# Cross-attention and a routed expert layer: the last group's routing moved between the first expert steps, and a gather ring of six tiles

### What is the reference?

```python
# x: 64 x 128 tokens of width 128; ctx: 64 x 77 x 96; all float32
x = x + xattn(layernorm(x), ctx)      # 16 heads of width 8, softmax over 77 keys
h = layernorm(x)                      # 8192 tokens
scores = sigmoid(h @ gate_w.T)        # 64 experts in 8 groups
# choose 4 groups by the sum of their two best (scores + bias), then the best 8 experts
w = chosen_scores / (sum + 1e-20) * 2.5
routed = sum_e w[:, e] * ((silu(h @ Wg[e].T) * (h @ Wu[e].T)) @ Wd[e].T)   # inner width 88
shared = (silu(h @ Sg.T) * (h @ Su.T)) @ Sd.T                              # inner width 176
out = x + routed + shared
```

### Which lines change?

- The last group's routing is taken out of the space between attention and the first expert step. Its parts are put between the expert steps on each engine: the choice of experts after step 0, the ranks after step 2, the rows in the page table after step 3, the second portion's table and the divisors after step 4. The last group's normalized rows, their transposes and logits come after the first page's rows are transposed.
- The ring of gather tiles has six tiles. The two new ones lie in the space of the scatters' row tiles, and the first gathers into them wait for the scatters.
- The sums stand at other steps: `BACK_STEP[n]` is 30 + ceil(2.3 (n + 1)) instead of 26 + (12 (n + 1) + 4) // 5.

```diff
-        rows = [sb(f"rows{i}", [P, G, D]) for i in range(ROWS_RING)]
+        rows_space = sb("rows_space", [P, ROWS_RING * G * D])
+        rows = [rows_space[:, i * G * D:(i + 1) * G * D].rearrange("p (u d) -> p u d", d=D) for i in range(ROWS_RING)]
-        back_ring = [... for space in (back_arena, route_space) for i in range(2)]
+        back_ring = [... for space in (back_arena, route_space, rows_space) for i in range(2)]
-        BACK_STEP = [24 + (12 * (n + 1) + 4) // 5 + 2 for n in range(NT)]
+        BACK_STEP = [30 + -(-23 * (n + 1) // 10) for n in range(NT)]
...
 GpSimd, gather(g, steps):
                 for u in range(G):
-                    wait(pool, d_fin, G * g + u - (G - 1))
+                    n = G * g + u
+                    b = n % BACK_RING
+                    if n < BACK_RING and b >= G:
+                        for r in (2 * (b - G), 2 * (b - G) + 1):
+                            pool.wait_ge(s_scat[r], 16 * G * K * NG // ROWS_RING)
+                    wait(pool, d_fin, n - (BACK_RING - 1))
...
 ScalarE:
             residual_out(NT - 1)
-            rows_normed(NG - 1)
-            normed2_out(NG - 1)
-            logits_out(NG - 1)
...
             rows_across(0)
+            rows_normed(NG - 1)
+            normed2_out(NG - 1)
+            logits_out(NG - 1)
             gate_out(0, 0)
...
 VectorE:
             route_groups(NG - 1)
-            route_masked(NG - 1)
-            route_top(NG - 1)
-            route_pages(NG - 1)
-            route_slots(NG - 1)
-            route_ended(NG - 1)
-            table(1)
-            route_sum(NG - 1)
-            drain()
-            (out_scale from score_sum)
...
             inner(0, 0)
             for j in range(STEPS):
                 expert_step(j)
+                if j == LAST_TOP:                    # 0
+                    route_masked(NG - 1)
+                    route_top(NG - 1)
+                if j == LAST_PLACES:                 # 3
+                    route_pages(NG - 1)
+                    route_slots(NG - 1)
+                if j == LAST_TABLE:                  # 4
+                    route_ended(NG - 1)
+                    table(1)
+                    route_sum(NG - 1)
+                    drain()
+                    out_scales()
...
 TensorE:
-            normed2_across(NG - 1)
-            logits(NG - 1)
-            ranks(NG - 1)
...
             pe.wait_ge(s_tab, 16)
-            pe.wait_ge(d_room, NG)
             pe.wait_ge(a_res, NT)
             turn(0, 0, 0)
+            normed2_across(NG - 1)
             gate_up(0)
+            logits(NG - 1)
...
                     expert_step(8 * i + q, ...)
+                    if isinstance(i, int) and 8 * i + q == LAST_RANKS:   # 2
+                        ranks(NG - 1)
...
             pe.wait_ge(s_tab, 32)
+            pe.wait_ge(d_room, NG)
```

More of the change, by code:

```diff
@@ L58 @@
 ROWS_RING = 4
+BACK_RING = 6
+LAST_TOP, LAST_PLACES, LAST_TABLE = 0, 3, 4
+LAST_RANKS = 2
 STEPS = BG
@@ L194, in moe_block @@
         t_exp_i = sb("t_exp_i", [P, TC], I32)
-        back_ring = [space[:, i * K * D:(i + 1) * K * D] for space in (back_arena, route_space) for i in range(2)]
+        back_ring = [space[:, i * K * D:(i + 1) * K * D]
+                     for space in (back_arena, route_space, rows_space) for i in range(2)]
         banks = ctx.enter_context(nc.psum_tensor("banks", [P, 8, 512], F32))
@@ L224, in moe_block @@
         s_yst = [sem(f"s_yst{r}") for r in range(RING)]
-        s_back = [sem(f"s_back{r}") for r in range(G)]
+        s_back = [sem(f"s_back{r}") for r in range(BACK_RING)]
         s_out = sem("s_out")
@@ L474, in gather @@
                 for u in range(G):
-                    wait(pool, d_fin, G * g + u - (G - 1))
+                    n = G * g + u
[4 more added lines that the diff above has]
+                    wait(pool, d_fin, n - (BACK_RING - 1))
                     for k in range(K):
                         nc.gpsimd.indirect_dma_start(
-                            out=back_ring[u][:, k * D:(k + 1) * D], out_offset=None, in_=expert_out[0:steps * G * P, :],
+                            out=back_ring[b][:, k * D:(k + 1) * D], out_offset=None, in_=expert_out[0:steps * G * P, :],
                             in_offset=bass.IndirectOffsetOnAxis(ap=slots[:, g, u, k:k + 1], axis=0)
-                        ).then_inc(s_back[u], 16)
+                        ).then_inc(s_back[b], 16)
             for g in range(NG):
@@ L1018, in _, with out_scales @@
             route_groups(NG - 1)
-            route_masked(NG - 1)
-            route_top(NG - 1)
-            route_pages(NG - 1)
-            route_slots(NG - 1)
-            route_ended(NG - 1)
-            table(1)
-            route_sum(NG - 1)
-            drain()
[L1028 to L1033, removed]
+            def out_scales():
+                v.tensor_scalar(out_scale[:, :], score_sum[:, :], 1e-20, None, ALU.add)
+                drain()
+                v.reciprocal(out_scale[:, :], out_scale[:, :])
+                drain()
+                v.tensor_scalar(out_scale[:, :], out_scale[:, :], ROUTED_SCALE, None, ALU.mult)
+                drain()
             h_v = b_h.rearrange("p (b u w) -> p b u w", b=2, u=2)
@@ L1052, in combine @@
             def combine(n):
-                dve.wait_ge(s_back[n % G], 16 * K * (n // G + 1))
-                part = back_ring[n % G]
+                dve.wait_ge(s_back[n % BACK_RING], 16 * K * (n // BACK_RING + 1))
+                part = back_ring[n % BACK_RING]
                 for half in (4, 2, 1):
@@ L1085, in _ @@
                 expert_step(j)
+                if j == LAST_TOP:
[8 more added lines that the diff above has]
+                    route_sum(NG - 1)
+                    drain()
+                    out_scales()
                 for n in range(NT):
```

### Where does the old version spend its time?

The page is one execution under the profiler, slowest core; times in us unless marked ns, Lnnn a source line. Parts: engine busy times, 40 slices in busy tenths (PEclk is TensorE's granted clock), DMA queues, the critical chain, the costliest instruction groups (busy, mean ns, idle before and its releaser), DMA issues.

```text
span 1470.9 us, 35378 instructions
## 1 busy us (share of the span) xinstructions
PE 1190.8 (81%) x12256; PEld 927.4 (63%) x12257; DVE 920.5 (63%) x2741; ACT 653.3 (44%) x1374; POOL 988.4 (67%) x1045
## 2 busy tenths in 40 slices
PE   6989988888888888828888888888888888888800
PEld 3656666666666666627767677677677677777700
DVE  5467777787777777864435555555555555555621
ACT  4656666666666655413433333333333333333300
POOL 1016677777777777777747777766676676667676
PEclk9999999999999999958999999999999999999955
DMA  9953333333333392125655666565666566566521
GB/s 309 243 138 118 115 121 121 122 121 121 121 121 121 125 280 66 60 89 146 188 161 169 177 175 180 167 177 166 168 180 169 162 181 171 155 175 184 155 81 54
DMA packets 244545, 222.69 MB, mean 151 GB/s; under 512 B 24811, under 2 KB 200288, under 8 KB 244064
## 3 DMA queue, kind: packets, MB, share of 16 engines
q1 hardware_dynamic: 200218, 145.20, 33.3%
q0 software_dynamic: 32768, 67.17, 16.3%
q10 hardware_dynamic: 11430, 8.67, 2.0%
HBM read 95.11 MB, written 125.83 MB: 150 GB/s over the span
## 4 chain that ended last, share of the span: by engine, by line
PE 34%; POOL 26%; DVE 15%; issue 13%; ACT 7%; DVEq 4%; DMA 1%; POOLq 0%; SPq 0%
POOL routed_rows L466 22%; PE banks L1300 11%; DVEq L702 4%; PE banks L1310 3%; PE banks L1320 3%; POOL route_space L477 3%; DVE arena L1042 2%; DVE arena L1040 2%; PE banks L1129 2%; ACT arena L659 2%; POOL arena L477 2%; ACT arena L653 2%; PE banks L1335 2%; PE banks L1329 2%; PE banks L1330 2%
## 5 line engine op out<-in xcount | busy, mean ns | idle before, releaser
L466 POOL DMA_INDIRECT routed_rows<-rows,slots x512 | 493.3, 963 | 252.8 <-issue 251.6
L477 POOL DMA_INDIRECT arena<-expert_out,slots x256 | 246.6, 963 | 118.8 <-issue 74.7
L477 POOL DMA_INDIRECT route_space<-expert_out,slots x256 | 243.7, 952 | 97.4 <-issue 74.5
L1300 PE MATMUL banks<-wall,arena 128*128 x1280 | 237.6, 329 | 45.5 <-issue 26.9
L1040 DVE TENSOR_TENSOR arena<-arena,banks 128x352 f32<-128x352 f32 x160 | 83.3, 521 | 296.5 <-ACT arena L659 292.4
L1300 PEld LDWEIGHTS banks<-wall,arena 128*128 128x128 f32 x1280 | 194.8, 192 | 85.1 <-issue 85.1
L554 ACT ACTIVATE arena<-banks 77x512 f32<-77x512 f32 x256 | 137.7, 587 | 181.9 <-PE banks L1149 175.8
L653 ACT ACTIVATE arena<-banks 128x512 f32<-128x512 f32 x160 | 95.5, 597 | 227.4 <-PE banks L1291 227.4
L1310 PE MATMUL banks<-wall,arena 88*128 x1280 | 172.3, 278 | 1.4 <-ACT arena L668 0.8
L1310 PEld LDWEIGHTS banks<-wall,arena 88*128 88x128 f32 x1280 | 162.5, 193 | 5.0 <-issue 4.2
L659 ACT ACTIVATE arena<-banks 128x356 f32<-128x356 f32 x160 | 74.7, 467 | 183.6 <-PE banks L1300 182.5
(11 more groups left out here) (168 smaller groups left out, 1722.9 us busy)
## 6 DMA issues: line engine op xcount, KB each, us to landing
routed_rows<-zeros SPq DMA_DIRECT2D x20, 2048.0 KB
arena<-routed_rows SPq DMA_DIRECT2D x160, 256.0 KB
expert_out<-arena SPq DMA_DIRECT2D x160, 256.0 KB
routed_rows<-rows,slots POOLq DMA_INDIRECT x512
normed_t<-xn_t ACTq DMA_DIRECT2D x16, 256.0 KB
arena<-normed_t SPq DMA_DIRECT2D x16, 256.0 KB
arena<-expert_out,slots POOLq DMA_INDIRECT x256
route_space<-expert_out,slots POOLq DMA_INDIRECT x256
```

Source lines behind the costliest of these rows:

```text
L466: nc.gpsimd.indirect_dma_start(out=routed_rows, out_offset=bass.IndirectOffsetOnAxis(ap=slots[:, g, u, k:k + 1], axis=0), in_=rows[r][:, u ...
L477: nc.gpsimd.indirect_dma_start(out=back_ring[u][:, k * D:(k + 1) * D], out_offset=None, in_=expert_out[0:steps * G * P, :], in_offset=bass ...
L1300: last = mm(banks[:, u // 2, (u % 2) * WGU:(u % 2 + 1) * WGU], b_xt[:, u * P:(u + 1) * P], wflat[:, bass.ds(ex[u], WST)][:, 0:WGU], start= ...
```

### How fast was the old version?

| | |
|---|---|
| time, median of 3 runs | 1471.94 us (1468.78 to 1472.21) |
| profiled execution: time, span | 1472.58 us, 1470.9 us |
| mean granted TensorE clock | 0.956 |
| TensorE busy | 1190.8 us (81%) |
| VectorE busy | 920.5 us (63%) |
| ScalarE busy | 653.3 us (44%) |
| GpSimd busy | 988.4 us (67%) |
| scatters (line 466), 512 | 493.3 us busy, 963 ns each |
| gathers (line 477), 512 | 490.3 us busy (246.6 and 243.7), 963 and 952 ns each |
| first gather starts | 773.8 us |
| first gather of the thirteenth group starts | 1299.47 us, after 4.52 us of waiting for a store of expert results |

### What was predicted before the run?

GpSimd was taken to set the end, by its scatters before step 24 and its result gathers after step 136. 1471.9 - 4.7 = 1467.2 us, with a little lost around the wait at 761 us: 1468 us, range 1462 to 1474.

### Did it help?

The kernel needs nearly the same time, 0.42% less.

The changed kernel takes 1467.12 us (median of 6 runs, 1464.36 to 1468.25) beside 1472.08 us for the kernel before (6 runs): ratio 0.9958, 95% interval 0.9941 to 0.9974, so 0.3 to 0.6% faster.

The account below looks back on a forecast made before the run.

Parts of the forecast that it names:

- the places of the sums: VectorE's sums among the expert steps: their new places hardly change the number of sums among the steps; no gain counted.
- the early start: Experts starting at the end of attention: steps 0 to 23 some 20 us earlier, ending in a wait at about 761 us.
- the ring of six: Last 128 gathers: waiting for combine of tile n-6 instead of n-4 lets them run back to back, 4.7 us less.
- The step that failed first: Step 136, for which the thirteenth group of gathers waits until 1299.5 us, was expected to be stored at the same time.
- the wait for the last scatter: Before step 24: its rows load only after every scatter, paced by GpSimd, has landed; the early lead ends there, about 761 us.
- The way named for the other side: TensorE resumes at clock 0.5 before step 24, sums stretch steps: step 136 9 us later, 1476 us; slower had chance 0.13.

### Why was the prediction right in its number and wrong in its reasons?

The forecast of 1468 us held (1467.12 us, ratio 0.9958), but by luck: two errors of nearly the same size cancelled. The stretch of 128 gathers that closes the program began 4.3 us earlier, which the prediction had excluded, and GpSimd's closing instruction, its DRAIN, lasted 6.3 us longer and cost about 3.5 us at the end, which it had left out.

The main cause of the measured gain is the places of the sums, that is, the expert steps at which VectorE adds up a tile's gathered rows. The prediction dismissed them: they "hardly change the number of sums among the steps", and that is true, with 45 before step 135 in both kernels. It never asked at which step of the eight they stand. The steps repeat in rounds of eight, and in the third of each VectorE also makes products for the shared expert: in one such step it was busy for 4.53 us of 4.90 with a sum and for 2.92 us of 4.00 without. A sum there makes the next step 0.90 us longer (medians of five traces), while one in the first, second, fourth or fifth step costs nothing. The old places had nine sums at such third steps before step 135, the new ones six, and the steps 23 to 135 took 522.0 us instead of 525.5. Two pairs of kernels show it in the time, each ratio beside the kernel before on the same chip. With the early start and four gather tiles in both, the old places gave a ratio of 0.9982 (0.9967 to 0.9997) and the new ones 0.9920 (0.9895 to 0.9945). With the ring of six and the early start left out in both, the old places gave 0.9990 (0.9971 to 1.0009), and with the sums of the third steps moved to the fourth, nothing else, the kernel took 1459.97 us, ratio 0.9913 (0.9893 to 0.9933).

The step that failed first is "I expect step 136 to be stored at the same time as before". The thirteenth group's gathers, which wait for it, began at 1295.20 us instead of 1299.47 us. In this pair of traces 3.5 us of these 4.3 us were won between steps 23 and 135 and 0.75 us before. The share of the places is known from more traces: the four with the old places took 522.7 to 527.5 us for these steps (mean 525.2), the five with the new ones 519.4 to 522.0 us (mean 520.8).

The ring of six was given the whole gain: "the last 128 gathers should run back to back: 4.7 us less". They did run so. But the term was too large, since three waits that add up to 4.7 us each took the place of an ordinary gap of 0.30 us; the stretch of these gathers shrank by 3.6 us. It also left out what follows them: with six tiles GpSimd's last drain takes 24.2 us instead of 17.9, ends 3.7 us behind the final store and so costs about 3.5 us. The ring alone measured a ratio of 0.9990 (0.9971 to 1.0009), no gain that can be told from none. And the waits that it removes go without it: with early start and old places four tiles left 4.7 us of them, with early start and new places four tiles left 0.3 us, and that kernel took 1464.09 us. So in the whole change the ring brings nothing that was seen and, by the trace, costs 3.5 us at the end (the intervals of the two ratios, 0.9895 to 0.9945 without it and 0.9941 to 0.9974 with it, just overlap).

The early start was said to move the first steps forward by some 20 us and to end in the wait for the last scatter, worth nothing. The move is smaller, and the rest nearly right: over five profiled executions with it and five without, its lead is 12.8 us at step 0, 4.4 us at step 6, since the routing between the steps takes the rest, and 2.8 us at step 23, where single executions of one kind lie up to 7 us apart. Alone it measured a ratio of 0.9982, 2.7 us. The prediction took the last scatter's landing as paced by GpSimd alone. But in the kernel before, the second page table's write stands in the queue of the loads behind those of step 23; SyncE waited 10.9 us for it, and the scatter, issued meanwhile at 757.43 us, landed 3.88 us later. In three other kernels with the write under way it took 5.6 to 9.0 us, and 2.2 us where the table had been read back before the scatter was issued. So a step train that comes earlier, and the write with it, can still help, although no run parts the two. A kernel in which only that write came earlier showed no gain (ratio 1.0009): step 24's rows were loaded 3.1 us earlier, but steps 5 and 6 had become longer by 2.2 and 1.6 us. How the 2.7 us split between the table and the steps stays open.

The way named for the other side was a stop of over ten us before step 24, after which TensorE runs at the granted clock of 0.50. A shorter stop came, and the clock after it: TensorE was busy for 1.11 us of the 3 from 761 to 764 us, and the clock was 0.50, its lower level (1.2 GHz), from 764 to 767 us. With the wait included, step 23 followed step 22 by 6.89 us instead of 6.07 us, 0.8 us more, and not the 9 us of that sentence.

The Trainium skill, "Perfetto Trace Analysis", section "DMA Instruction — SWDGE (GPSIMD)", says that the recorded end of a DMA that GpSimd issues is the end of writing its descriptors, not of moving the data. The trace agrees: the last gather's record is 0.94 us long, and its data came 2.52 us after its start. That is why the end of a kernel that closes with gathers has to be read behind the last gather's record.

### What carries over to other kernels?

When periodic work is placed between steps, ask not only how many pieces there are, but in which step of the period each falls: measure a step's length with and without the piece, place by place, and keep the pieces out of the steps in which the engine has no idle time. When a wait on the last stretch is removed, follow the program to its very end, the closing instructions of each engine's queue included, before counting the wait as won. A number that comes out right says little of its reasons: undoing the parts one by one showed that the places of the sums carry most of the gain, the early start a little, and that the ring, to which all of it had been given, takes part of it back.

### What did the runs show of the hardware?

GpSimd's closing drain began some 14 us before the last of the gathers in its queue started, and its length was 17.9 us in every kernel with four gather tiles and four semaphores (17.88 to 17.91 us in five of them) and 24.2 us in every kernel with six (24.17 to 24.20 us in five). Neither the waits between the gathers nor (in one execution) four more waits in GpSimd's program changed it. With six it ended 9.2 us behind the last gather's record, with four 2.9 us.

A write of 2.5 KB that puts the page table down word by word held SyncE for 10.9 us in the kernel before. Where it stood among the row loads, two steps behind it took 5.94 and 5.78 us instead of 3.77 and 4.13. A scatter of rows that GpSimd issued while it was under way landed 3.9 to 9.0 us after its start in four traces, against 2.2 us in those in which the table had been read back before.
